# Value products by halves, a gating row in four pieces, and casts that wait for one chunk of x fewer

**Trace summary.** How to read it: one execution, slowest core, us unless ns; L and a number is a source line. 1 busy time by engine, 2 the same in 40 slices (tenths; PEclk the granted TensorE clock), 3 DMA queues, 4 the chain that set the end, 5 groups by cost and what they waited for, 6 DMA issues and landing times.

```text
span 852.7 us, 15408 instructions; the slowest of 8 cores (848.5 to 852.7 us)
## 1 busy us (share of the span) xinstructions
PE 733.6 (86%) x4585; PEld 370.8 (43%) x4660; DVE 489.1 (57%) x1323; ACT 438.8 (51%) x850; POOL 118.9 (14%) x164
## 2 busy tenths in 40 slices
PE   0656878999999999999867998689999999999994
PEld 0633444544555555555433443234444444444442
DVE  3336967888777778999977888883500311100120
ACT  2133264877878787777766999675034200233000
POOL 7021000002000000000202545233220001000001
PEclk9999999999999999999978999999999999999997
DMA  8999999328999996200434899999999213100113
GB/s 154 176 158 162 233 235 221 111 107 202 176 172 139 140 143 135 81 27 25 139 98 78 154 205 243 230 197 251 204 199 166 76 26 49 26 1 1 25 25 50
DMA packets 43299, 111.71 MB, mean 131 GB/s; under 512 B 5841, under 2 KB 6097, under 8 KB 43218
## 3 DMA queue, kind: packets, MB, share of 16 engines
q0 software_dynamic: 26896, 65.80, 48.5%
q1 hardware_dynamic: 16322, 44.92, 17.8%
HBM read 104.66 MB, written 52.43 MB: 184 GB/s over the span
## 4 chain that ended last, share of the span: by engine, by line
PE 61%; DVE 13%; issue 12%; DMA 7%; ACT 4%; POOL 1%; DVEq 1%; another core or an unknown queue 0%; POOLq 0%; ACTq 0%; SPq 0%
PE pX L1496 6%; PE pCR L1496 6%; PE pVA L1308 6%; PE pVB L1310 6%; PE pX L1352 5%; DMA WVb<-WV 5%; PE pCR L1352 5%; PE pVB L1513 3%; PE pCB L1513 3%; PE pCA L1512 3%; PE pVA L1512 3%; ACT ob L568 3%; DVE p1s L721 2%; PE pCB L1343 1%; DVE K123f L728 1%
## 5 line engine op out<-in xcount | busy, mean ns | idle before, releaser
L1310 PE MATMUL pVB<-WVb,hT 128*128 128x512 bf16 x256 | 99.6, 389 | 0.5 <-issue 0.3
L1308 PE MATMUL pVA<-WVb,hT 128*128 128x512 bf16 x252 | 97.9, 389 | 1.7 <-DVE big L1072 1.6
L1352 PE MATMUL pX<-OWb,ob 128*128 128x512 bf16 x256 | 62.2, 387 | 1.3 <-ACT ob L568 1.0
L1352 PE MATMUL pCR<-OWb,ob 128*128 128x512 bf16 x255 | 60.3, 379 | 0.1
L1496 PE MATMUL pX<-OWb,x 128*128 128x512 bf16 x252 | 60.1, 379 | 0.2
L1496 PE MATMUL pCR<-OWb,x 128*128 128x512 bf16 x250 | 60.0, 379 | 0.3
L1237 DVE TENSOR_TENSOR h<-pVA,Rb 128x512 f32<-128x512 f32 x4 | 2.8, 692 | 100.0 <-PE pVB L1513 100.0
L709 ACT ACTIVATE WVb<-pX,hcol 128x512 bf16<-128x512 f32 x16 | 11.0, 687 | 87.7 <-PE pX L1496 87.7
L568 ACT ACTIVATE ob<-pX,bvF 128x128 bf16<-128x128 f32 x128 | 36.4, 367 | 29.4 <-PE pX L1336 29.4
L405 POOL TENSOR_SCALAR n2g<-n2c 128x1 f32<-128x1 f32 x32 | 7.7, 240 | 300.7 <-ACT big L583 203.2
L524 ACT ACTIVATE hbf<-x,nb,rs 128x1024 bf16<-128x1024 f32 x32 | 39.7, 1239 | 3.9 <-DVE nb L925 3.7
(11 more groups left out here) (352 smaller groups left out, 1819.9 us busy)
## 6 DMA issues: line engine op xcount, KB each, us to landing
x<-x_in SPq DMA_DIRECT2D x32, 512.0 KB, 13.4
y<-x SPq DMA_DIRECT2D x32, 512.0 KB, 13.9
x<-wmod POOLq DMA_DIRECT2D x24, 512.0 KB, 48.9
y<-x POOLq DMA_DIRECT2D x24, 512.0 KB, 10.8
d_hw<-hw POOLq DMA_DIRECT2D x4, 2048.0 KB, 91.7
x<-d_hw POOLq DMA_DIRECT2D x4, 2048.0 KB, 18.0
x<-hw POOLq DMA_DIRECT2D x4, 2048.0 KB, 38.4
d_h<-ob SPq DMA_DIRECT2D x20, 256.0 KB, 5.5
```

The costliest lines, as they stand in the source:

```text
L1308: e.matmul(T["pVA"], T["hT"][:, j * 128:(j + 1) * 128], T["WVb"][:, j * 1024: j * 1024 + 512], start=(j == 0), stop=(j == 7))
L1310: m = e.matmul(T["pVB"], T["hT"][:, j * 128:(j + 1) * 128], T["WVb"][:, j * 1024 + 512: (j + 1) * 1024], start=(j == 0), stop=(j == 7))
L1352: m = e.matmul(T[bank], T["outT"][:, j * 128:(j + 1) * 128], T["OWb"][:, j * 1024 + half * 512: j * 1024 + half * 512 + 512], start=(j == ...
```

**Starting point.**

| | before |
|---|---|
| measured, 3 runs | 858.1 us median (855.73, 858.1, 907.4) |
| profiled execution | 854.25 us, span 852.7 us |
| TensorE busy | 733.6 us (86%) |
| VectorE busy | 489.1 us (57%) |
| ScalarE busy | 438.8 us (51%) |
| GpSimd busy | 118.9 us (14%) |
| chain that ended last | PE 61%, DVE 13%, issue 12%, DMA 7%, ACT 4% |

**Computes.**

```python
mod = silu(c) @ wmod                       # sa, ca, ga, sb, cb, gb
ga, gb = sign(ga) * max(|ga|, .25), sign(gb) * max(|gb|, .25)
h = layernorm(x) * (1 + ca) + sa
cross, diag, extra = exp(clip(h@k1 + p1)), exp(clip(h@k2)), exp(clip(h@k3))
values = h @ value_weight                  # 16 heads x 64
num = cumsum(cross * values) * p2e * extra + values * diag
den = cumsum(cross) * p2e * extra + diag
x = x + ga * ((num / den) @ output_weight)
h = layernorm(x) * (1 + cb) + sb
s = h @ routing_token                      # selects 1024 of 4096 rows
x = x + gb * (light_ffn(h) + heavy_ffn(h[selected]) at the selected rows)
```

**Modification.** TensorE now does the carry of the chunk before first, then all of the first half of the value products, with the key sums in its middle, and then the second half. Each half has its own semaphore, and VectorE weights the first half ahead of the last step of the shares. The gating row of the feed-forward part is worked out in chunks 9 to 12 in place of 8 and 9, with one wait fewer per half. The score comes ahead of the second scaling. The casts in memory wait for all of x but chunk 31.

```diff
 pool_program:
-    for k in range(NXS):
+    for k in range(NXS - 1):
         e.wait_ge(S["x", k], 16 * (NCH // NXS))
+    e.wait_ge(S["x", NXS - 1], 16 * (NCH // NXS - 1))
 dve_program:
-    def gain_row(half):
+    def gain_open(half):
+        g = T["h2x"][:, half * 512:(half + 1) * 512]
         e.wait_ge(S["mod_ev"], 5 + half)
-        half_gain(T["h2x"][:, half * 512:(half + 1) * 512])
-        e.engine_nop().then_inc(S["gbb"], 1)
+        e.scalar_tensor_tensor(T["v_gm"], g, -1.0, g, ALU.mult, ALU.max)
+        e.tensor_scalar(T["v_gs"], g, 0.0, 0.5, ALU.is_ge, ALU.subtract).then_inc(S["dve"], dve.up())
+        e.wait_ge(S["dve"], dve.n)
+
+    def gain_close(half):
+        g = T["h2x"][:, half * 512:(half + 1) * 512]
+        e.scalar_tensor_tensor(g, T["v_gm"], 0.25, T["v_gs"], ALU.max, ALU.mult).then_inc(S["gbb"], 1)
-    def weighted(c):
-        e.wait_ge(S["vals"], c + 1)
+    def weighted_a(c):
+        e.wait_ge(S["vals_a"], c + 1)
         e.wait_ge(S["cr"], c + 1)
         if c > 0:
             e.wait_ge(S["car"], c)
         e.tensor_tensor(heads(T["cvA"], 8), heads(T["pVA"], 8), per_head(T["crbf"][:, 0:8], 8), ALU.mult)
+    def weighted_b(c):
+        e.wait_ge(S["vals"], c + 1)
         e.tensor_tensor(heads(T["cvB"], 8), heads(T["pVB"], 8), per_head(T["crbf"][:, 8:16], 8),
                         ALU.mult).then_inc(S["cv"], 1)
 the loop over chunks, VectorE:
+        weighted_a(c)
         shares_close(c)
...
-        weighted(c)
+        weighted_b(c)
...
+        if GAIN_AT <= c < GAIN_AT + 4:            # GAIN_AT = 9
+            half = (c - GAIN_AT) // 2
+            if (c - GAIN_AT) % 2 == 0:
+                gain_open(half)
+            else:
+                gain_close(half)
+        for n in SCORE_AT[c]:
+            score(n)
         if PRE_AT <= c < PRE_AT + NPRE:
             second_scale(c - PRE_AT)
-        for n in SCORE_AT[c]:
-            score(n)
...
-        if c in (MOD_AT + 5, MOD_AT + 6):
-            gain_row(c - MOD_AT - 5)
 the loop over chunks, TensorE:
         key_proj(c)
-        val_proj(c, 0, 4)
-        key_sums(c)
         if c > 0:
             carry_on(c - 1)
-        val_proj(c, 4, 8)
+        val_proj_a(c, 0, 4)
+        key_sums(c)
+        val_proj_a(c, 4, 8)
+        val_proj_b(c)
```

More of the change, by code:

```diff
@@ L60 @@
     "kcol",
-    "ln_mv", "bn", "ln_sum", "ln_mu", "ln_sq", "ln_rs", "ln_nb", "hn", "hn_tp", "hTe", "kproj", "vals", "kk_c", "kk_d", "cr", "dw",
+    "ln_mv", "bn", "ln_sum", "ln_mu", "ln_sq", "ln_rs", "ln_nb", "hn", "hn_tp", "hTe", "kproj", "vals_a", "vals", "kk_c", "kk_d", "cr", "dw",
     "dens", "den_read", "den_s", "ab", "cv", "cum", "t2", "t1", "car", "ot_a", "ot_b", "oTe", "o_a", "o_b", "xh_a", "xh_b",
@@ L838 @@
 MOD_AT = 3
+GAIN_AT = 9
 STATS_AT = [[], [], [4, 5], [6, 7], [8, 9], [10, 11]] + [[] for _ in range(6, NCH)]
@@ L1068, in own_part @@
         if c > 0:
-            e.wait_ge(S["ot_b"], c)
+            e.wait_ge(S["ot_a"], c)
         e.wait_ge(S["ab"], c + 1)
         e.tensor_tensor(heads(T["t2"][:, 0:512], 8), heads(T["pVA"], 8), per_head(T["ab"][:, 0:8], 8), ALU.mult)
+        if c > 0:
+            e.wait_ge(S["ot_b"], c)
         e.tensor_tensor(heads(T["t2"][:, 512:1024], 8), heads(T["pVB"], 8), per_head(T["ab"][:, 8:16], 8),
@@ L1302, in key_proj, with val_proj_a @@
                  start=False, stop=True).then_inc(S["kproj"], 1)
-    def val_proj(c, lo, hi):
+    def val_proj_a(c, lo, hi):
         if lo == 0 and c > 0:
@@ L1307, in val_proj, with val_proj_b @@
         for j in range(lo, hi):
-            e.matmul(T["pVA"], T["hT"][:, j * 128:(j + 1) * 128],
-                     T["WVb"][:, j * 1024: j * 1024 + 512], start=(j == 0), stop=(j == 7))
+            m = e.matmul(T["pVA"], T["hT"][:, j * 128:(j + 1) * 128],
+                         T["WVb"][:, j * 1024: j * 1024 + 512], start=(j == 0), stop=(j == 7))
+        if hi == 8:
+            m.then_inc(S["vals_a"], 1)
+    def val_proj_b(c):
+        for j in range(8):
             m = e.matmul(T["pVB"], T["hT"][:, j * 128:(j + 1) * 128],
                          T["WVb"][:, j * 1024 + 512: (j + 1) * 1024], start=(j == 0), stop=(j == 7))
-        if hi == 8:
-            m.then_inc(S["vals"], 1)
+        m.then_inc(S["vals"], 1)
     def carry_on(c):
```

**Estimate beforehand.** TensorE was taken to bound the attention loop up to about 340 us, VectorE from 350 us, with ScalarE the new limit. 8.4 + 1.9 + 0.5 = 10.8 us off some 857 us gave 846 us, 840 to 856 in 8 of 10.

**Effect.** New time over old: 0.9882, so faster.

The changed kernel takes 845.7 us (median of four executions; 845.25 to 848.35) against 855.7 us before (median of 858.1, 855.73 and 855.04): ratio 0.9882, 95% interval 0.9856 to 0.9909. The change makes the kernel 1.2% faster, clear of noise and inside 2%. The prediction said 846, 840 to 856.

What follows compares the result with a forecast made beforehand.

Steps and rivals of the forecast that it cites:

- The main cause: Attention loop: VectorE weights the first half of the value products while TensorE multiplies the second; cumulative products start without waiting.
- the next limit: Attention loop: ScalarE's four head blocks end at 252.27 us, so the projection can start near 252.35, 0.35 us sooner.
- The size of that term: TensorE's waits ahead of the cumulative products: 24 waits x 0.35 us = 8.4 us saved.
- The 0.55 us of idle time: TensorE's idle time before the cumulative products near 252 us, as read from the profile of the kernel before.
- VectorE's gap in the late chunks: Weighting the first half fills 0.24 us between reciprocal and shares in 8 late chunks: 1.9 us saved.
- The order of score and second scaling moves no work: VectorE's attention loop: putting the score ahead of the second scaling moves no work; no time given to it.
- The casts in memory ... nothing: Casts start a few microseconds earlier, but their results are wanted much later: no gain.
- The forecast's strongest way to a slower time: Late gating row holds x's last load and y's stores some 35 us; backlog stalls second normalisation at spills: about 862 us.
- The gating row: Moving it leaves two chunks where VectorE was loaded for four where it has slack: 0.5 us net saved.

**Why the prediction was right in its total and wrong in its parts.**

**The main cause, right.** The change is faster because VectorE weights the first half of the value products while TensorE still multiplies the second half. With everything as changed but the first half weighted only after both were done, the ratio to the kernel before was 1.0009 (interval 0.9983 to 1.0035) where the changed kernel has 0.9882. The usual length of chunks 15 to 24, counted from the end of one chunk's key products to the next one's, went back from 9.84 to 10.11 us. The prediction named this mechanism, and also that the four head blocks of ScalarE would be the next limit. The second is borne out too: 0.22 us of extra products ahead of the projection cost nothing (9.84 us per chunk still).

The Trainium skill, Perfetto Trace Analysis, section Matmuls, advises that matmul groups go through different PSUM banks so that the evacuation of one overlaps the next group's products. The traces agree, for groups that follow one another: both kernels use two banks, but filled in alternation both were ready only at the end, and filled one after the other the first was read 1.35 us before the second (251.69 and 253.04 us).

**The size of that term, too large.** The forecast was 0.35 us for each of 24 waits of TensorE ahead of the cumulative products, 8.4 us. Each was worth 0.28 us, because the projection starts 0.14 us after the head blocks end and not 0.08. The 0.55 us of idle time that the forecast read is 0.34 us, as a matmul record is missing from that row; the sum did not rest on it. From chunk 12 to 24 the gain was 3.1 us. In the chunks after 24 VectorE set the length, so the waits there (six of the 24 lie between 340 and 400 us) should not have been counted beside the gain of VectorE. Of the 9.8 us that the loop gained in all, 6.1 us remain for this term when the 2.5 us of the late chunks and the 1.2 us of the gating row are taken off.

**VectorE's gap in the late chunks, right in kind.** The forecast was 8 x 0.24 = 1.9 us from the weighting that fills the gap ahead of the shares. From chunk 24 to 31 the changed kernel gained 2.5 us. But it got them only together with the next point: with the value products in halves and nothing else changed, chunk 25 fell from 10.50 to 10.07 us, and chunks 26 to 30 rose to 10.91.

**"The order of score and second scaling moves no work", wrong.** The forecast put this at nothing. It moves no work, but it moves a wait: the scaling writes a buffer that ScalarE reads until its row is written out, and the score ahead of the scaling needs nothing from ScalarE. With the value products in halves and nothing else changed, VectorE waited 4.2 us there in six waits, and chunks 26 to 30 took more than the 10.53 us of the kernel before. With the scaling put back ahead of the score in the changed kernel, chunks 27 to 30 took the same 10.9 us, chunk 31 began 3.9 us later, and the ratio was 0.9962. The kernel before has no such wait in its list, but it had no slack either: in most chunks the scaling began 0.18 us after the row's end, which is just when it begins after a wait. The step that failed was to judge an order by the waits of before only. How much of the 2.5 us the filled gap brought and how much the new order is not shown, as the order was not changed by itself on the kernel before. Without the early weighting it did not help: with everything as changed but the first half weighted late, chunks 25 to 31 took 10.8 to 10.9 us.

**"The casts in memory ... nothing", wrong.** The forecast looked at when their results are needed and not at what they hold up while they run. Chunk 31 of x is loaded after the gating row, and the change moves that row to chunk 12. With the casts waiting for chunk 31 again, they were issued at 225 us in place of 193, and the DMA engines were still full when the first normalised rows were written to memory. One such write of 256 KB took 18.4 us, VectorE and TensorE stood still for 9.1 us on the slowest core, chunk 31 began 7.4 us later than as changed, and the ratio was 0.9970. The forecast's strongest way to a slower time was this stall at the first spills, at 862 us, but put down to the backlog of stores. The stall is real and comes about when the casts are left as they were: with the gating row moved alone the kernel took 860.8 us, slower than before (ratio 1.0052, interval 1.0033 to 1.0071). How much of the DMA load there is casts and how much is stores was not separated; starting the casts 32 us earlier, with the stores as they were, removes the stall, because the DMA engines do this work from 200 to 220 us (share 1.02), where they otherwise stand idle (0.01).

The Trainium skill, DMA: Bandwidth & Descriptors, section Issuing engines are not separate DMA queues, says that transfers issued by different engines run on the same 16 DMA engines and interleave. By that, casts in GpSimd's queue can slow a spill in SyncE's, and the trace agrees: 18.4 us with a DMA share of 1.00 around it, against a median of 2.0 us for the first three spills of the changed kernel.

**The gating row, too small.** The forecast was 0.5 us. From chunk 9 to 14 the changed kernel took 49.85 us, and with the value products in halves and the row in its old place it took 51.06: 1.2 us.

So the total came out in part by luck. The forecast was 10.8 us; the kernel gained 10.0 us, and its loop 9.8: 6.1 from TensorE's waits (forecast 8.4), 2.5 in the late chunks (1.9) and 1.2 from the gating row (0.5), errors that partly cancel. And two omissions cancel: its sum left out the losses that the halves and the moved gating row bring by themselves, and put at nothing the two edits that avert them. Without the new score order 3.9 us of the loop's gain are gone, without the edit to the casts 7.4.

**What to carry to other kernels.**

When two accumulations feed a slower reader, finish one bank before the other, and then look again at every instruction of the reader for a buffer that it now wants back too soon; put work that waits for nothing ahead of it. When a step is moved later, follow what its semaphore releases through every queue, down to loads and background transfers: what stood ready long before may come to run at the moment of the first tight transfer. A list of waits shows only the waits that exist, so for each event that a change brings earlier, note also the margin by which the next release was met (here none: in the kernel before, without a wait, the buffer was taken as soon after its release, 0.18 us, as with the value products in halves after a wait).

**What the runs showed of the hardware.**

With the casts held back until all of x was loaded, the stall cost more than the wait itself. TensorE stood idle from about 351 to 360 us and was busy again from then on; its granted clock was 0.50 from 355 to 365 us, which is the lower of its two levels, 1.2 GHz, and 1.00 again from 365 on. At 0.50 the two carry products started 0.40 us apart where in the changed kernel they start 0.23 us apart. With only the gating row moved, a stall at the same place took the granted clock to 0.62 from 360 to 365 us and 0.70 from 365 to 370. I had not expected a DMA wait in the middle of a dense loop to reach the clock.
